# One query tile's scores issued ahead of the blend and rank sums, and dense keys in alternating row halves

## The chip, the cores and the metric

The kernel runs on one core of a Trainium2 chip. The metric is the device time of one execution in microseconds (us). Before the change the median of three runs was 14,005.83 us (13,984.07 to 14,025.32).

## The reference

The program is a small tower of token selection, attention and expert layers on 4 batches of 2,048 tokens with 64 features. The change lies in the last layer, an attention over a product-key memory with 8 heads:

```python
q = (x @ Wq).reshape(b, n, HEADS, DIM) * DIM ** (-0.5)
kv_scores, indices = _pk(x, Wq_pk, pk_keys)
k = jnp.einsum('bnhk,bnhkd->bnhd', kv_scores, keys_table[ind])
v = jnp.einsum('bnhk,bnhkd->bnhd', kv_scores, values_table[ind])
sim = jnp.einsum('bihd,bjhd->bhij', q, k)
sim = jnp.where(causal, sim, neg)
attn = jax.nn.softmax(sim, axis=-1)
out = jnp.einsum('bhij,bjhd->bhid', attn, v)
```

`_pk` picks, for each token and head, the 16 best of 64 x 64 = 4,096 table rows by the sum of two 64-way scores, and gives them softmax weights. Each token's key and value are weighted sums of those 16 rows. Then comes causal attention over the 2,048 tokens.

## The kernel before

The last layer is `mix_heads` (from L2106). Its work comes as 32 pairs of a batch and a head. A pair has four quads of four tiles of 128 tokens. There are two ways to make a quad's keys and values. For 20 pairs ("g", gathered) GpSimd gathers the 16 rows of each token by indirect transfers (L2272), ScalarE weights them (`part_up`, L2473, "spread") and VectorE sums them (L2708). For the other 12 ("d", dense) the weighted sum runs over the whole table: for each of 32 table tiles (`TILES`) a "piece" rebuilds the softmax weights W of 512 tokens, and TensorE multiplies them with the table tile, 128 rows x (64 key + 64 value) columns, which stands in `values`. There are 48 dense quads of 32 pieces, 1,536 pieces.

A piece k goes through these operations. `level(k)` on TensorE sums ranks into a PSUM bank (L2363); `lift(k)` on ScalarE makes V of it (L2515); `cross(k)` on TensorE adds up four matmuls (L2369, L2370); `grow(k)` on ScalarE takes the exp into W (L2519); `blend(k)` on TensorE accumulates `acc` (L2379). The bank is DX or the fourth bank of S; the pieces in the set `second` use the latter, never in a sub-step whose tile or next tile has depth 12 or more (`wide`). V and W exist once. After the 32 pieces of a quad VectorE divides `acc` into `stage` (`store`, L2737) and ScalarE copies that into the columns of `kvT["d"]`.

The attention takes one query tile n (128 tokens) in each sub-step s. Its depth (0 to 15) is its place in the sequence, so it needs depth + 1 tiles of keys, in chunks of 512. `scores(n)` on TensorE fills S[128 x up to 2,048] (L2330) and exists once, so it waits for the exp of tile n - 1. `peak(n)` on VectorE masks S and takes the row maximum (L2719), `attend(n)` on ScalarE takes the exp into `prob` (L2502), `flip` on TensorE transposes it (L2337), ScalarE copies that into `probT` (`take_flip`, L2511), `mixing` on TensorE multiplies it with the values (L2347), and VectorE scales the result into h (`scale`, L2728).

All engines run written-out loops over the sub-steps s, and each engine takes its own instructions in order. A sub-step holds three pieces, ten spread copies, one tile of attention and some rarer work that shares the PSUM tile T (`extras`: similarities, queries, key and value turns). TensorE's order at the head of a sub-step (L2423 to L2430) is: `onward` of the first piece, then `scores` of the next tile, then a wait for this tile's exp. `onward(k)` issues `blend(k - 1)` and `level(k)`, with level first if piece k uses the other bank than piece k - 1. Then for each chunk c come flip, cross, mixing, an extra, and `onward` of the next piece (L2431 to L2441). ScalarE's order (L2564 to L2587) is: attend, lift of the first piece, three spread copies, and then for each chunk take_flip, grow, an extra, three spread copies, lift of the next piece. VectorE's (L2739 to L2793) is: peak, store if a quad has ended with the first piece, scale of the tile before, and then the selection of the 16 best, ranks, and sums.

Key rows. The score matmuls contract 64 rows, half of the array. `kvT` holds keys in one half of its 128 rows and values in the other, and `qT` holds the queries in both halves. `key_rows` (L2243) says in which half a chunk's keys stand: for gathered pairs it alternates by chunk, for dense pairs it is always the lower half. For dense pairs the half follows from the column order of the table in `values`, which SyncE loads once for each of the 12 pairs in four transfers of eight table tiles (L2253 to L2262), each after the blends that last read these tiles.

Of the kernel before, what the change touches and what calls it, by code (L numbers as in the profile page):

```python
# [21 lines left out]
B, D, SEQ = 4, 64, 2048  # L22
# [1949 lines left out]
D_HEADS = [(b, n) for b in range(B) for n in range(GATHERED[b], HEADS)]  # L1972
# [3 lines left out]
QUAD = 4  # L1976
DQ, GQ = QUAD * len(D_HEADS), QUAD * len(G_HEADS)
QUADS = DQ + GQ
STEPS = QUAD * (QUADS + LAG) + 1
TILES = KEYS * KEYS // P  # L1980
# [94 lines left out]
def dense_quad(d):  # L2075

    return *D_HEADS[d // QUAD], d % QUAD


def first_piece(s):  # L2080

    return TILES * DQ * (s - PIECES_FROM) // (QUAD * QUADS)
# [23 lines left out]
def mix_heads(nc, table, h, hT, ident, ones, wsim, iota, wq, wo, mask, lanes, sel, counts, push, least):  # L2106
# [12 lines left out]
    def tile_at(s):  # L2119

        n = s - QUAD * LAG
        return n if 0 <= n < QUAD * QUADS else None
# [5 lines left out]
    def pieces(s):  # L2128

        return list(range(max(first_piece(s), 0), max(min(first_piece(s + 1), TILES * DQ), 0)))  # L2130
# [25 lines left out]
    second, spare = set(), False  # L2156
# [6 lines left out]
    def extras(s):  # L2163

        uses = []
        if made_at(s):
            kind, g = made_at(s)
            uses += [(x, kind, g) for x in (("q", "kv", "vo") if kind == "g" else ("q", "vo"))]
        if dense_picked(s, 5) is not None:
            uses += [("ranks", dense_picked(s, 5)), ("centred", dense_picked(s, 5))]  # L2170
        p, t = pick_at(s + 1)
        if t == 0:
            uses.append(("sim", p))
        if dense_picked(s, 7) is not None:
            uses.append(("inverse", dense_picked(s, 7)))
        return uses

    def chunks(s):

        return depth[tile_at(s)] // 4 + 1 if tile_at(s) is not None else 0  # L2180

    def turns(s):

        return max(chunks(s), len(pieces(s)), len(extras(s)))
# [9 lines left out]
    with Scope(nc, "l3m") as u:  # L2194
# [17 lines left out]
        values, centred = u.sb("values", [P, TILES, KV]), u.sb("centred", [P, QUAD, 2, KEYS])  # L2212
# [16 lines left out]
        grown, blended = u.sem("grown"), u.sem("blended")  # L2229
        staged, placed = u.sem("staged"), u.sem("placed")  # L2230
        tabled = [u.sem(f"tabled{i}") for i in range(4)]
# [2 lines left out]

        UNITS = QUAD * GQ
        PER_B = UNITS // B
        HEAD_PIECES = QUAD * TILES

        def arrived(unit):

# [1 line left out]

        def key_rows(kind, c):  # L2243

            return c % 2 * D if kind == "g" else 0

        def cols(kind, g):

# [3 lines left out]

        @block.sync  # L2253
        def _(sp):
            for head in range(len(D_HEADS)):
                b, n, _ = dense_quad(QUAD * head)
                src = table[n * KEYS * KEYS:(n + 1) * KEYS * KEYS].rearrange("(t p) d -> p t d", p=P)
                for i in range(4):
                    t = slice(i * TILES // 4, (i + 1) * TILES // 4)
                    if head:  # L2260
                        sp.wait_ge(blended, HEAD_PIECES * head - TILES + t.stop)
                    sp.dma_start(values[:, t], src[:, t]).then_inc(tabled[i], 16)  # L2262

        @block.gpsimd
        def _(pool):
# [14 lines left out]
        def _(pe):  # L2280
# [26 lines left out]
            def make_vo(kind, g):  # L2307
                base, n, c, lo = cols(kind, g)
                v = D - key_rows(kind, c)
                if kind == "d":  # L2310
                    pe.wait_ge(placed, g + 1)
                fresh_T("vo", kind, g)
                for t in range(QUAD):
                    at = c * CH + t * P
                    last = pe.matmul(T[:, t * D:(t + 1) * D], kvT[kind][v:v + D, at:at + P], wo[v:v + D, n, :],
                                     start=True, stop=True)
                last.then_inc(t_made, 1)

            def scores(n, behind):
                kind, g = kinds[n]  # L2320
                i, slot = depth[n], n // QUAD % 2
                t = n % QUAD
                if n:
                    pe.wait_ge(expd, n)
                if i >= 3 * QUAD and behind:
                    pe.wait_ge(grown, behind)
                pe.wait_ge(t_taken, T_at["vo", kind, g] + 1)
                for c in range(i // 4 + 1):
                    hi, k = min((i + 1) * P, (c + 1) * CH), key_rows(kind, c)
                    last = pe.matmul(S[:, c * CH:hi], qT[k:k + D, slot, t * P:(t + 1) * P],  # L2330
                                     kvT[kind][k:k + D, c * CH:hi], start=True, stop=True)
                last.then_inc(scored, 1)

            def flip(n, c):
                fresh_T("flip", n, c)
                for a in range(4 * c, min(4 * c + 4, depth[n] + 1)):
                    last = pe.transpose(T[:, (a % 4) * P:(a % 4 + 1) * P], prob[:, a * P:(a + 1) * P], ident[:])  # L2337
                last.then_inc(t_made, 1)

            def mixing(n, c):  # L2340
                kind, g = kinds[n]
                pe.wait_ge(t_taken, T_at["flip", n, c] + 1)
                if n >= 1 and c == 0:

                    pe.wait_ge(scaled, n)
                for a in range(4 * c, min(4 * c + 4, depth[n] + 1)):
                    last = pe.matmul(O[:, n % 2 * D:(n % 2 + 1) * D],  # L2347
                                     probT[:, (chunk0[n] + c) % 2, (a % 4) * P:(a % 4 + 1) * P], vo[kind][:, a, :],
                                     start=(a == 0), stop=(a == depth[n]))
                last.then_inc(mixed, 1)  # L2350
# [15 lines left out]
            def cross(k):  # L2366
                pe.wait_ge(lifted, k + 1)
                for i, x in enumerate((high, mid, tail)):
                    pe.matmul(bank(k), sel[:, k % TILES, :], x[:, k // TILES % 2, :], start=(i == 0), stop=False)  # L2369
                pe.matmul(bank(k), push[:], V[:], start=False, stop=True).then_inc(crossed, 1)  # L2370

            def blend(k):
                tile = k % TILES
                if tile % 8 == 0 and k % HEAD_PIECES < TILES:
                    pe.wait_ge(tabled[tile // 8], 16 * (k // HEAD_PIECES + 1))
                if tile == 0 and k:
                    pe.wait_ge(staged, k // TILES)
                pe.wait_ge(grown, k + 1)
                pe.matmul(acc[:], values[:, tile, :], W[:], start=(tile == 0),  # L2379
                          stop=(tile == TILES - 1)).then_inc(blended, 1)  # L2380

            def onward(k):
                if other(k):
                    level(k)
                if k >= 1:
                    blend(k - 1)
                if not other(k):
                    level(k)
# [16 lines left out]
            def extra(use):  # L2405
                if use[0] == "sim":
                    similarities(use[1])
                elif use[0] == "q":
                    make_q(*use[1:])
                elif use[0] == "kv":  # L2410
                    make_kv(*use[1:])
                elif use[0] == "vo":
                    make_vo(*use[1:])
                elif use[0] == "inverse":
                    spread_inverse(use[1])
                else:
                    turn_dense(*use)

            similarities(0)
            for s in range(STEPS):  # L2420
                n, nxt = tile_at(s), tile_at(s + 1)
                todo = pieces(s)
                if todo:  # L2423
                    onward(todo[0])
                elif pieces(s - 1):
                    blend(TILES * DQ - 1)
                if nxt is not None:
                    scores(nxt, max((k + 1 for k in second if k < first_piece(s)), default=0))
                if n is not None:
                    pe.wait_ge(expd, n + 1)  # L2430
                for c in range(turns(s)):  # L2431
                    if c < chunks(s):
                        flip(n, c)
                    if c < len(todo):
                        cross(todo[c])
                    if c < chunks(s):
                        mixing(n, c)
                    for use in extras(s)[c:c + 1]:
                        extra(use)
                    if c + 1 < len(todo):  # L2440
                        onward(todo[c + 1])  # L2441
# [494 lines left out]
```

## Time and profile before

| | |
|---|---|
| median of three runs | 14,005.83 us |
| the profiled execution, its own time | 13,975.63 us |
| its span, first to last instruction | 13,973.9 us |
| TensorE busy | 9,618.3 us, 69% |
| VectorE busy | 9,605.7 us, 69% |
| GpSimd busy | 7,029.9 us, 50% |
| ScalarE busy | 6,633.3 us, 47% |
| mean granted TensorE clock | 0.843 |

PE is TensorE's matmuls, PEld its weight loads, DVE VectorE, ACT ScalarE, POOL GpSimd, SP SyncE. A row of the timeline gives the start and the duration in us, engine, line, operation, the tile it writes and those that it reads, the shapes, and in brackets the idle time of the engine ahead of it with what ended that. Neighbouring instructions of one kind are merged (x8 is eight instructions). A float32 matmul of the program shows as two matmuls, so x8 for scores is four chunks. The tiles of the last layer carry the name l3m_ and the tile's own name. A row of waits gives the total in us, how many times, and the longest. PEclk is the granted clock as a share of 2.4 GHz.

### The profile page before, as it was taken

Reading aid. Unit: us, or ns where it says so; the run is one execution under the profiler, and the core shown is the slowest. Engines: PE = TensorE matmul, PEld = TensorE weight load, DVE = VectorE, ACT = ScalarE, POOL = GpSimd, SP = SyncE. Lnnn points to the kernel's source line nnn. Section 1 sums busy time; section 2 is a strip of 40 time slices with the busy share of each in tenths; the row PEclk is TensorE's granted clock in tenths of the full one; section 3 lists DMA queues with packets and bytes.
Section 4 is the critical chain, followed back from the end, with each engine's and each line's share of the span. In section 5 each row is a group of like instructions: output and inputs, shape, how many; then the busy total and the mean of one; then the engine's idle time right before and its main releaser. Section 6 shows DMA issues by size and latency. Waiting matters only on the chain.

```text
span 13973.9 us, 136161 instructions
## 1 busy us (share of the span) xinstructions
PE 9618.3 (69%) x37421; PEld 5073.4 (36%) x38012; DVE 9605.7 (69%) x22115; ACT 6633.3 (47%) x13997; POOL 7029.9 (50%) x5868
## 2 busy tenths in 40 slices
PE   1556455555545666278888888888888888888887
PEld 0343122222213123134444444444444444444444
DVE  3332988888883874776777777777777777767761
ACT  0111333333421012166666666666666666666663
POOL 3000566666660000176666666666666666656661
PEclk9655777777775777599999999999999999999996
DMA  1000222222220000011111111111111111111110
GB/s 25 1 15 3 92 103 97 97 98 97 99 94 10 12 8 6 23 51 49 46 47 46 46 47 46 46 45 51 42 49 43 50 43 48 47 46 45 48 46 18
DMA packets 288953, 672.57 MB, mean 48 GB/s; under 512 B 114114, under 2 KB 170993, under 8 KB 253786
## 3 DMA queue, kind: packets, MB, share of 16 engines
q0 software_dynamic: 168448, 338.54, 8.4%
q1 hardware_dynamic: 119818, 326.20, 6.7%
q8 instruction: 269, 4.41, 0.1%
q14 instruction: 418, 3.42, 0.1%
HBM read 647.53 MB, written 8.42 MB: 47 GB/s over the span
## 4 chain that ended last, share of the span: by engine, by line
PE 28%; ACT 14%; DVE 9%; issue 4%; DVEq 3%; another core or an unknown queue 0%; ACTq 0%
PE l3m_S L2330 6%; PE l3m_O L2347 5%; ACT l3m_spread L2473 5%; PE l3m_DX L2369 4%; ACT l3m_V L2515 2%; PE l3m_T L2337 2%; ACT l3m_prob L2502 2%; PE l3m_acc L2379 2%; PE l3m_S L2369 2%; DVEq L2645 1%; PE l3m_DX L2370 1%; DVE l3m_hot L2649 1%; DVE l3m_nmax L2719 1%; PE l3m_T L2297 1%; DVE l3m_hot L2646 1%
## 5 line engine op out<-in xcount | busy, mean ns | idle before, releaser
L2272 POOL DMA_INDIRECT l3m_got<-in_l_table,l3m_row x5120 | 5078.0, 992 | 2821.3 <-issue 1518.7
L2473 ACT ACTIVATE l3m_spread<-l3m_got,l3m_weight 128x128 f32<-128x128 f32 x5120 | 1927.7, 494 | 43.8 <-issue 42.8
L2379 PE MATMUL l3m_acc<-l3m_W,l3m_values 128*128 128x512 f32 x3072 | 1692.2, 633 | 212.1 <-ACT l3m_W L2519 189.9
L1262 POOL TENSOR_TENSOR m_mul<-m_st,m_wide_c 128x2048 f32<-128x2048 f32 x256 | 1157.5, 4522 | 149.3 <-DVE m_st L1415 143.0
L2728 DVE SCALAR_TENSOR_TENSOR tower_h<-l3m_O,l3m_pinv,tower_h 128x64 f32<-128x64 f32 x512 | 145.2, 284 | 1381.0 <-PE l3m_O L2347 1363.5
L2511 ACT ACTIVATE l3m_probT<-l3m_T 128x512 f32<-128x512 f32 (+3 forms) x1280 | 680.2, 531 | 745.5 <-PE l3m_T L2337 737.0
L1295 PE MATMUL m_W<-m_mul,tower_ident 128*128 128x512 f32 (+1 forms) x1536 | 839.4, 668 | 207.6 <-POOL m_mul L1262 206.7
L2519 ACT ACTIVATE l3m_W<-l3m_DX 128x512 f32<-128x512 f32 x971 | 579.8, 597 | 673.3 <-PE l3m_DX L2370 664.4
L1308 PE MATMUL m_W<-m_split,l1a_sel 128*128 128x512 bf16 x968 | 355.6, 451 | 777.4 <-DVE m_st L1415 757.8
L2347 PEld LDWEIGHTS l3m_O<-l3m_vo_g,l3m_probT 128*128 128x128 f32 x5440 | 752.1, 202 | 245.5 <-ACT l3m_probT L2511 171.8
L2347 PE MATMUL l3m_O<-l3m_vo_g,l3m_probT 128*128 128x64 f32 x5440 | 770.2, 284 | 60.0 <-ACT l3m_probT L2511 58.9
L2330 PE MATMUL l3m_S<-l3m_kvT_g,l3m_qT 64*128 64x512 f32 (+3 forms) x1600 | 515.9, 638 | 394.5 <-ACT l3m_prob L2502 393.6
L2337 PE MATMUL l3m_T<-tower_ident,l3m_prob 128*128 128x128 f32 x4352 | 774.8, 297 | 13.3 <-ACT l3m_vo_g L2494 5.7
L2337 PEld LDWEIGHTS l3m_T<-tower_ident,l3m_prob 128*128 128x128 f32 x4352 | 551.5, 152 | 617.8 <-issue 456.3
L2708 DVE TENSOR_REDUCE l3m_kv<-l3m_spread 128x128 f32<-128x2048 f32 x320 | 727.2, 2272 | 6.9 <-ACT l3m_spread L2473 6.8
L2379 PEld LDWEIGHTS l3m_acc<-l3m_W,l3m_values 128*128 128x128 f32 x3072 | 521.8, 194 | 477.3 <-ACT l3m_W L2519 409.8
L2719 DVE TENSOR_REDUCE l3m_nmax<-l3m_S 128x1 f32<-128x128 f32 (+15 forms) x512 | 661.1, 1291 | 39.4 <-issue 0.7
L2502 ACT ACTIVATE l3m_prob<-l3m_S,l3m_nmax 128x128 f32<-128x128 f32 (+15 forms) x512 | 590.9, 1154 | 189.6 <-DVE l3m_nmax L2719 189.0
L2515 ACT ACTIVATE l3m_V<-l3m_DX,l3k_least 128x512 bf16<-128x512 f32 x971 | 649.2, 669 | 61.4 <-PE l3m_DX L2363 49.4
L1405 DVE TENSOR_TENSOR m_W<-m_dtx,m_W 128x1024 f32<-128x1024 f32 x512 | 618.3, 1208 | 22.0 <-PE m_W L1308 21.4
L1415 DVE TENSOR_TENSOR_SCAN m_st<-m_dA,m_st,m_W 128x1024 f32<-128x1024 f32 x256 | 600.7, 2347 | 22.0 <-issue 2.7
L1415 DVE TENSOR_TENSOR_SCAN m_st<-m_dA,m_W 128x1024 f32<-128x1024 f32 x256 | 585.4, 2287 | 41.4 <-POOL m_mul L1262 5.4
(689 smaller groups left out, 20383.1 us busy)
## 6 DMA issues: line engine op xcount, KB each, us to landing
m_wide_c<-l1a_c SPq DMA_DIRECT2D x256, 1024.0 KB, 4.6
l3m_got<-in_l_table,l3m_row POOLq DMA_INDIRECT x5120, 2.5
l3m_values<-in_l_table SPq DMA_DIRECT2D x48, 512.0 KB
l0i_img<-in_l_x SPq DMA_DIRECT2D x4, 1024.0 KB, 8.1
l2r_x<-l2a_hT SPq DMA_DIRECT2D x8, 512.0 KB, 5.5
qp_inw<-in_q_inw SPq DMA_DIRECT2D x1, 2336.0 KB, 7.8
l_kept<-l0t_xt,l0t_row POOLq DMA_INDIRECT x128, 2.2
l1a_c<-m_mul SPq DMA_DIRECT2D x16, 128.0 KB, 2.5
```

The source lines that it names most:

```text
L1262: pool.tensor_tensor(mul[:, k % 2], st[:, k % 2], wide_c[:, k % CRING], ALU.mult).then_inc(multiplied, 1)
L1295: last = pe.matmul(W[:, 1, lo:hi], ident[:], mul[:, k % 2, lo:hi], start=(k == 0), stop=(k == 2 * DS - 1))
L1415: dve.tensor_tensor_scan(st[:, k % 2, half(hf, k)], dA[:, k % 2, half(hf, k)], W[:, 0, half(hf, k)], first, ALU.mult, ALU.add).then_inc(sw ...
L2272: pool.indirect_dma_start(got[:, unit % GOT, j, :], None, table, bass.IndirectOffsetOnAxis(ap=row[:, unit // QUAD % RING, unit % QUAD, j:j ...
L2330: last = pe.matmul(S[:, c * CH:hi], qT[k:k + D, slot, t * P:(t + 1) * P], kvT[kind][k:k + D, c * CH:hi], start=True, stop=True)
L2337: last = pe.transpose(T[:, (a % 4) * P:(a % 4 + 1) * P], prob[:, a * P:(a + 1) * P], ident[:])
L2347: last = pe.matmul(O[:, n % 2 * D:(n % 2 + 1) * D], probT[:, (chunk0[n] + c) % 2, (a % 4) * P:(a % 4 + 1) * P], vo[kind][:, a, :], start=( ...
L2369: pe.matmul(bank(k), sel[:, k % TILES, :], x[:, k // TILES % 2, :], start=(i == 0), stop=False)
L2379: pe.matmul(acc[:], values[:, tile, :], W[:], start=(tile == 0), stop=(tile == TILES - 1)).then_inc(blended, 1)
L2473: copy = act.activation(spread[:, unit % 2, :, j], got[:, unit % GOT, j, :], ACT.Copy, scale=weight[:, g % RING, t, j:j + 1])
L2502: act.activation(prob[:, 0:to], S[:, 0:to], ACT.Exp, bias=nmax[:, n % 2:n % 2 + 1], accum_out=psum[:, n % 2:n % 2 + 1]).then_inc(expd, 1)
L2515: act.activation(V[:], S[:, 3 * CH:] if k in second else DX[:], ACT.Relu, bias=least[:], scale=-1.0).then_inc(lifted, 1)
```

## The change

Two edits in `mix_heads`. In TensorE's loop, `scores` of the next tile moves ahead of `onward` of the first piece (and ahead of the last blend, at the end). And dense keys of chunks 1 and 2 of each pair go to the upper row half, those of chunks 0 and 3 stay in the lower: `values` is loaded with key and value columns swapped for these two quads. Quads 1 and 2 share a load, so there are three loads a pair, each of four quarters, and each quarter is now two transfers of 64 columns; each waits for the blends of the quad before, and the first blend of each quarter waits for its load.

```diff
         def key_rows(kind, c):
-            return c % 2 * D if kind == "g" else 0
+            return D if c in ((1, 3) if kind == "g" else (1, 2)) else 0
+
+        def table_load(d):
+            return 3 * (d // QUAD) + (0, 1, 1, 2)[d % QUAD]
...
-            for head in range(len(D_HEADS)):
-                b, n, _ = dense_quad(QUAD * head)
+            for d in range(DQ):
+                if d and table_load(d) == table_load(d - 1):
+                    continue
+                b, n, c = dense_quad(d)
                 src = table[n * KEYS * KEYS:(n + 1) * KEYS * KEYS].rearrange("(t p) d -> p t d", p=P)
+                k = key_rows("d", c)
                 for i in range(4):
                     t = slice(i * TILES // 4, (i + 1) * TILES // 4)
-                    if head:
-                        sp.wait_ge(blended, HEAD_PIECES * head - TILES + t.stop)
-                    sp.dma_start(values[:, t], src[:, t]).then_inc(tabled[i], 16)
+                    if d:
+                        sp.wait_ge(blended, TILES * (d - 1) + t.stop)
+                    sp.dma_start(values[:, t, k:k + D], src[:, t, 0:D]).then_inc(tabled[i], 16)
+                    sp.dma_start(values[:, t, D - k:2 * D - k], src[:, t, D:2 * D]).then_inc(tabled[i], 16)
...
-                if tile % 8 == 0 and k % HEAD_PIECES < TILES:
-                    pe.wait_ge(tabled[tile // 8], 16 * (k // HEAD_PIECES + 1))
+                if tile % 8 == 0:
+                    pe.wait_ge(tabled[tile // 8], 32 * (table_load(k // TILES) + 1))
...
                 todo = pieces(s)
+                if nxt is not None:
+                    scores(nxt, max((k + 1 for k in second if k < first_piece(s)), default=0))
                 if todo:
                     onward(todo[0])
                 elif pieces(s - 1):
                     blend(TILES * DQ - 1)
-                if nxt is not None:
-                    scores(nxt, max((k + 1 for k in second if k < first_piece(s)), default=0))
                 if n is not None:
                     pe.wait_ge(expd, n + 1)
```

## Rows read from the trace of the kernel before

**Rows 1.** Windows view, last stage: stretch, its length, busy us, PEclk, DMA share, GB/s.
```profile
6058.60:13942.40 7883.80, 6480.84 (x28769) 3571.34 (x29296) 5487.80 (x17479) 5139.22 (x12192) 4945.21 (x4991) 0.94 0.16 45
```

**Rows 2.** The page, part 4, chain that ended last by line, share of the span.
```profile
PE l3m_S L2330 6%; PE l3m_O L2347 5%; ACT l3m_spread L2473 5%; PE l3m_DX L2369 4%; ACT l3m_V L2515 2%; PE l3m_T L2337 2%; ACT l3m_prob L2502 2%; PE l3m_acc L2379 2%; PE l3m_S L2369 2%; DVEq L2645 1%; PE l3m_DX L2370 1%; DVE l3m_hot L2649 1%; DVE l3m_nmax L2719 1%; PE l3m_T L2297 1%; DVE l3m_hot L2646 1%
```

**Rows 3.** Waits of PE, ACT and DVE, last stage: total us, times, longest.
```profile
PE l3m_S L2330 <- ACT l3m_prob L2502: 528.2, 396, 7.1
...
ACT l3m_probT L2511 <- PE l3m_T L2337: 727.1, 615, 8.3
ACT l3m_W L2519 <- PE l3m_DX L2370: 638.3, 914, 2.0
...
ACT l3m_prob L2502 <- DVE l3m_nmax L2719: 189.0, 121, 7.4
...
DVE tower_h L2728 <- PE l3m_O L2347: 1349.3, 277, 18.1
DVE l3m_stage L2737 <- PE l3m_acc L2379: 261.5, 39, 11.2
```

**Rows 4.** Timeline, head of a gathered sub-step, next tile of depth 7.
```profile
9364.36 1.12 PE L2379 MATMUL l3m_acc<-l3m_W,l3m_values 128*128 128x512 f32 x2 [0.47 <-ACT l3m_W L2519]
9364.51 0.98 ACT L2502 ACTIVATE l3m_prob<-l3m_S,l3m_nmax 128x896 f32<-128x896 f32 x1
...
9365.49 0.68 ACT L2515 ACTIVATE l3m_V<-l3m_S,l3k_least 128x512 bf16<-128x512 f32 x1
...
9365.64 1.13 PE L2330 MATMUL l3m_S<-l3m_kvT_g,l3m_qT 64*128 64x512 f32 x4 [0.15 <-ACT l3m_prob L2502]
9366.06 1.09 ACT L2473 ACTIVATE l3m_spread<-l3m_got,l3m_weight 128x128 f32<-128x128 f32 x3
...
9366.70 0.66 PE L2337 MATMUL l3m_T<-tower_ident,l3m_prob 128*128 128x128 f32 x4
...
9367.19 0.38 PE L2369 MATMUL l3m_S<-l3m_high,l3k_sel 128*128 128x512 bf16 x1
...
9367.40 0.60 ACT L2511 ACTIVATE l3m_probT<-l3m_T 128x512 f32<-128x512 f32 x1 [0.24 <-PE l3m_T L2337]
...
9368.26 0.60 ACT L2519 ACTIVATE l3m_W<-l3m_S 128x512 f32<-128x512 f32 x1 [0.27 <-PE l3m_S L2370]
```

**Rows 5.** Timeline, head of a gathered sub-step, next depth 15; then the following head.
```profile
9999.50 1.99 PE L2330 MATMUL l3m_S<-l3m_kvT_g,l3m_qT 64*128 64x512 f32 x8 [1.45 <-ACT l3m_prob L2502]
...
10002.11 0.60 ACT L2511 ACTIVATE l3m_probT<-l3m_T 128x512 f32<-128x512 f32 x1 [1.10 <-PE l3m_T L2337]
...
10002.98 0.60 ACT L2519 ACTIVATE l3m_W<-l3m_DX 128x512 f32<-128x512 f32 x1 [0.27 <-PE l3m_DX L2370]
...
10016.04 1.08 PE L2379 MATMUL l3m_acc<-l3m_W,l3m_values 128*128 128x512 f32 x2
...
10016.95 0.38 PE L2363 MATMUL l3m_DX<-l3m_ranksT,l3k_sel 128*128 128x512 bf16 x1
...
10017.37 0.69 ACT L2515 ACTIVATE l3m_V<-l3m_DX,l3k_least 128x512 bf16<-128x512 f32 x1 [0.15 <-PE l3m_DX L2363]
```

**Rows 6.** Timeline, heads of two dense sub-steps, next depths 15 and 9.
```profile
9244.62 3.70 PE L2330 MATMUL l3m_S<-l3m_kvT_d,l3m_qT 64*128 64x512 f32 x8
...
9248.95 0.60 ACT L2511 ACTIVATE l3m_probT<-l3m_T 128x512 f32<-128x512 f32 x1 [2.67 <-PE l3m_T L2337]
9249.81 0.60 ACT L2519 ACTIVATE l3m_W<-l3m_DX 128x512 f32<-128x512 f32 x1 [0.27 <-PE l3m_DX L2370]
...
9761.45 2.41 PE L2330 MATMUL l3m_S<-l3m_kvT_d,l3m_qT 64*128 64x512 f32 x6 [0.36 <-ACT l3m_prob L2502]
...
9764.49 0.60 ACT L2511 ACTIVATE l3m_probT<-l3m_T 128x512 f32<-128x512 f32 x1 [1.53 <-PE l3m_T L2337]
```

**Rows 7.** DMA view, last stage: queue, packets, MB, share of 16 engines.
```profile
q1 hardware_dynamic: 45760, 23.07, 1.0%
```

**Rows 8.** Timeline of PE, scores behind a long wait.
```profile
9869.26 4.63 PE L2330 MATMUL l3m_S<-l3m_kvT_d,l3m_qT 64*128 64x512 f32 x5 [2.38 <-ACT l3m_prob L2502]
```

**Rows 9.** Windows of four sub-steps: two gathered of depth 11, two dense of depth 1.
```profile
9867.60:9889.40 21.80, 18.64 (x77) 12.06 (x80) 15.59 (x37) 10.86 (x25) 5.65 (x6) 0.77 0.06 16
10303.60:10318.60 15.00, 13.07 (x72) 8.06 (x72) 11.21 (x28) 10.47 (x24) 5.05 (x6) 1.00 0.16 49
9406.50:9417.50 11.00, 8.85 (x27) 4.09 (x29) 8.90 (x33) 7.37 (x21) 8.44 (x9) 0.84 0.20 56
10043.00:10054.90 11.90, 8.04 (x35) 3.96 (x37) 11.00 (x36) 8.87 (x23) 9.10 (x10) 1.00 0.19 55
```

More of the change, by code:

```diff
@@ L2236, in mix_heads @@
         PER_B = UNITS // B
-        HEAD_PIECES = QUAD * TILES
         def arrived(unit):
```

## The prediction

> **What bounds the kernel now.** I read the windows view first. The last stage, from the first softmax exp to the last, takes 7,884 us of the 13,974 us span, TensorE is busy 6,481 us of it and ScalarE 5,139 us, and the mean granted clock is 0.94 [rows 1]. All edits lie in it: 512 query tiles, so 7,884 / 512 = 15.4 us a sub-step. No engine is full, so I went on to the chain that ended last: it alternates between TensorE and ScalarE, and TensorE's scores (L2330) head its list with 6% of the span, 838 us [rows 2]. Nearly every score burst is therefore on the path. The waits view says what each one waits for: TensorE waits 528 us in 396 places for the exp of the current tile (L2502), which has to read the S bank before new scores may overwrite it. ScalarE waits 727 us for flipped probabilities (L2511). VectorE waits 1,349 us for the mixed output before it scales a tile, and ScalarE's exp waits for VectorE's maximum (L2719) only 189 us in 121 places [rows 3]. VectorE has room; the bound is the chain TensorE to ScalarE and back within a sub-step.
>
> What the order around the scores does can be read in one sub-step [rows 4]. The exp starts at 9364.51. Beside it TensorE runs the blend (9364.36, 1.12 us), and the rank sum ("level", L2363) is done too, since ScalarE's lift (L2515) starts at 9365.49, as soon as the exp is over. From there two strands run side by side: TensorE does scores (9365.64, 1.13 us) and flip (9366.70), ScalarE lift and three spread copies (to 9367.15). They meet at ScalarE's copy of the flip, 9367.40, which waited just 0.24 us.
>
> **The reorder.** Nothing is removed or added: 512 times the first blend and level are issued behind the scores instead of ahead of them. The scores start no earlier in most sub-steps, because the exp releases them either way. But TensorE is in order, so blend and level lose their cover, the exp; and ScalarE is in order, so lift waits for level, and the three spread copies, the flip's copy and grow (L2519) are queued behind lift. The two strands become one: scores, level, lift, spread copies, flip's copy.
>
> Level first. In the code, 390 of the 512 sub-steps with pieces change bank at their first piece; there `onward` puts level ahead of blend. In [rows 4] level would start where the flip does, 9366.70, take 0.38 us [rows 5], and lift would start at 9367.12. From lift's start to the end of the copies is 9365.49 to 9367.15, 1.66 us. The flip's copy comes at 9368.78 instead of 9367.40: 1.38 us late. TensorE does blend and flip in the meantime (0.91 us from blend's start to the next matmul [rows 5], 0.49 us from flip's start to the cross sums [rows 4]), so the cross sums start at 9368.3 and last 1.03 us; grow starts at 9369.4 instead of 9368.26, 1.14 us late. I take 1.2 us. What follows in the sub-step hangs on these two, so it shifts as a whole.
>
> Blend first, mostly at depths 12 to 15. From blend's start to lift's start is 10016.04 to 10017.37, 1.33 us. In the gathered sub-step of [rows 5] scores end at 10001.49 and blend starts 0.07 us before that; lift 10002.75, flip's copy 10004.41 instead of 10002.11, grow 10005.0 instead of 10002.98. I take 2.0 us.
>
> **Alternate row halves.** Four full chunks take 3.70 us for a dense tile, all in one half, and 1.99 us for a gathered one, whose chunks alternate [rows 5, 6]. So a second chunk in the other half rides along: (3.70 - 1.99) / 2 = 0.86 us for each. The new pattern (low, high, high, low) pairs chunks 0 with 1 and 2 with 3, like the gathered one. Per 16 dense tiles this saves four times 0.86 us at depths 8 to 11, about 2.1 us over depths 4 to 7 and 5.6 us over 12 to 15: 11.2 us, times 12 heads 134 us. It pays back part of the delay. Dense, depth 15 [rows 6]: scores end at 9246.61, lift 9247.87, flip's copy 9249.53 instead of 9248.95, and grow, 0.6 us on, 9250.13 instead of 9249.81: 0.3 to 0.6 us. Dense, depth 9: 2.41 us become 1.55, lift 9763.35, flip's copy 9765.01 instead of 9764.49, 0.5 us. I take 0.4 us for both.
>
> **The sum on the path.** By the next tile, 497 sub-steps have both pieces and scores: 243 gathered with level first at 1.2 us (292), 69 gathered with blend first at 2.0 us (138), 47 dense of depths 0 to 3 at 1.2 us (56), 138 other dense at 0.4 us (55): 541 us. Where the exp waits for VectorE, the shift is swallowed: at most the 189 us of [rows 3], at least nothing; each of the 121 takes at most its own length or the shift of 1.2 us, about 0.9 us, 110 us. What is late next everywhere else is the same chain.
>
> The last blend of a dense quad is the first piece in 16 of 48; there VectorE's store (L2737) waits for it with scale and the whole top-16 work queued behind. Store already waits 261 us [rows 3]; blend comes some 3.5 us later, 0 to 60 us in all. I take 20: of the 1,349 us of slack at scale some is left.
>
> The table loads go from 12 to 36, each in twice as many pieces, 288 transfers for 48. 44 loads now take 1.0% of sixteen DMA engines over the stage [rows 7], 1,261 engine-us, 1.8 us each on all sixteen. I take nothing: between the blend that frees a quarter and the one that needs it lie 24 pieces, 8 sub-steps, 123 us. SP does nothing else here. Without that cover 144 quarters at 3.6 us would cost 520 us; the lead excludes it.
>
> **The clock.** TensorE's idle time ahead of the scores, 528 us or 1.03 us a sub-step [rows 3], grows by what no longer covers it, about 1.3 us. After a wait of 2.38 us the scores at 9869.26 ran at the lower level (1.2 GHz) [rows 8], and that sub-step (gathered, depth 11) shows clock 0.77 and 21.8 us, against 15.0 us at 1.00 for another of that depth [rows 9]. Its half-clock part is 2 x 0.23 x 21.8 = 10.0 us, so a microsecond at half clock cost 0.68. A dense pair at depth 1 gives the other end: 11.0 us at 0.84, 11.9 us at 1.00, so -0.9 / (2 x 0.16 x 11.0) = -0.26. The middle is 0.21; I take 0.3, a little above it, since half the clock can hardly speed a sub-step up. Half-clock time is 2 x 0.06 x 7,884 = 946 us now; in proportion to the idle time, (1.03 + 1.3) / 1.03, it grows by about 1,190 us. That is an estimate from these rows: 350 us, between -300 and +800.
>
> The Trainium skill (TensorE: Matmul & The Clock Gate, "Loop structure matters more than you think") says that a loop that holds TensorE up between its matmuls runs them cold, and so speaks against this change. By that the 2.38 us row is what most sub-steps would come to look like; taken to its end it is the third rival.
>
> Sum: 541 - 110 + 20 + 350 = 801 us. The profiled execution took 13,975.6 us, which makes 14,777; the median before is 30 us above that execution, so 14,807, say 14,810 us. Ends: 541 - 189 - 300 = +52 and 541 + 60 + 800 = +1,401 us; range 14,100 to 15,450.
>
> **Rivals.**
> 1. Faster. The delayed lift is absorbed by waits that ScalarE has later anyway (727 us at the flip, 638 us and more at the cross sums [rows 3]), and in the 116 sub-steps where TensorE comes after the exp (512 less 396) the scores move up by about the blend (some 1.0 us), VectorE's maximum with them. Then 134 + 116 = 250 us are won: 14,006 - 250 = 13,756. It decides once the lift's delay costs less than 250 / 497 = 0.5 us a sub-step. Against it: the flip's wait is the strand lift would have to hide behind, and in [rows 4] it is 0.24 us; the exp, not the maximum, releases scores.
> 2. The halves don't take effect, as chunks 1 and 2 share a half and TensorE takes matmuls in order. Then dense sub-steps cost like gathered ones, 134 us more: 14,940, still inside the range. Against it: two pairs need only neighbours.
> 3. The clock falls at the head of nearly every sub-step, so that half the stage runs at 1.2 GHz: 3,942 - 946 = 3,000 us more at 0.3 is 900 us instead of the 350 in the sum: 15,360; at 0.45, 1,350 us: 15,810. For it: the 2.38 us row; against: the 11.0 us pair.
> 4. Delay and gain cancel: 14,006.
>
> **Chances.** Forecast with the second rival 0.74, third rival 0.12 (half of it above my range), fourth 0.04, faster 0.10. So the range leaves out about 0.2. A measurement of this kernel tells 0.3%, 42 us, from no change: faster 0.10, same 0.04, slower 0.86.
>
> **What would show it.** In the changed kernel's profile lift (L2515) should wait for level, some 1.2 us in 390 places and more in others, where it now hardly waits; the idle time ahead of the scores should double; dense bursts of four chunks should last 1.99 us; the mean clock should fall to about 0.88 ((946 + 1,190) / 8,685 is 25% at half clock); waits for VectorE's maximum should shrink. Wrong if lift's wait is there but the sub-step is no longer, if the clock stays at 0.94, or if blend waits for a table.

## The result: 6.7% slower

The changed kernel takes 14,943.8 us (median of 8 runs, 14,930.8 to 14,955.1), against 14,003.2 us before: a ratio of 1.0673 with a 95% interval of 1.0661 to 1.0684, or 941 us more. The profiled execution took 14,977.4 us, 1,002 us more than that of before. Everything that was lost was lost in the last stage: its first exp starts at 6,059.8 us as it did before (6,058.6), and from there to the last exp the kernel now needs 8,884 us instead of 7,884 us [rows 1].

The page of the changed kernel, part 1 and the chain by engine of part 4:

```profile
span 14975.6 us, 136511 instructions
...
PE 10029.2 (67%) x37423; PEld 5232.7 (35%) x38012; DVE 9604.9 (64%) x22115; ACT 6627.6 (44%) x13997; POOL 7009.3 (47%) x5868
...
PE 33%; ACT 17%; DVE 4%; issue 4%; another core or an unknown queue 2%; DVEq 1%; ACTq 0%
```

VectorE and ScalarE do the same work in the same busy time as before; TensorE is busy 411 us longer (10,029.2 less 9,618.3) with the same matmuls. 403 us of that lie in the last stage, and there the windows view (columns as in [rows 1]) shows a lower clock:

```profile
6059.80:14944.10 8884.30, 6884.23 (x28774) 3729.73 (x29299) 5486.77 (x17479) 5132.91 (x12192) 4925.01 (x4993) 0.86 0.17 46
```

The granted clock fell from 0.94 to 0.86. Added up over the stretches at half clock (1.2 GHz) in the two traces, the half-clock time within the last stage rose from 965 us to 2,416 us.

The waits of the changed kernel in the last stage answer to [rows 3] (scores are L2336 now, the exp L2508, lift L2521, level L2369, the flip's copy L2517, the maximum L2725):

```profile
PE l3m_S L2336 <- ACT l3m_prob L2508: 1111.0, 484, 6.9
...
ACT l3m_V L2521 <- PE l3m_DX L2369: 711.5, 311, 6.3
ACT l3m_V L2521 <- remote: 507.6, 148, 6.3
ACT l3m_probT L2517 <- PE l3m_T L2343: 365.0, 497, 5.3
ACT l3m_V L2521 <- PE l3m_S L2369: 347.8, 148, 4.4
...
ACT l3m_prob L2508 <- DVE l3m_nmax L2725: 89.5, 47, 4.8
...
DVE tower_h L2734 <- PE l3m_O L2353: 2128.8, 352, 14.4
DVE l3m_stage L2743 <- PE l3m_acc L2385: 463.1, 47, 15.5
```

Four readings. TensorE's wait for the exp doubled, 528 to 1,111 us. Lift, which had hardly waited, waits 711.5 + 507.6 + 347.8 = 1,567 us for level (in the row with "remote" the matmul it waited for is taken to be one whose record is missing). These rows hold the lifts of all pieces; the first lifts of the sub-steps alone waited 1,500 us in 497 places, 3.0 us each. The exp's wait for VectorE's maximum fell from 189 to 90 us, so about 100 us of the delay went into that wait. And VectorE waits longer in both of its places; it has even more room.

The same gathered sub-step as in [rows 5], timeline of the changed kernel, at full clock:

```profile
10511.59 1.99 PE L2336 MATMUL l3m_S<-l3m_kvT_g,l3m_qT 64*128 64x512 f32 x8 [1.19 <-ACT l3m_prob L2508]
...
10513.50 1.12 PE L2385 MATMUL l3m_acc<-l3m_W,l3m_values 128*128 128x512 f32 x2
...
10514.88 0.69 ACT L2521 ACTIVATE l3m_V<-l3m_DX,l3k_least 128x512 bf16<-128x512 f32 x1 [3.35 <-remote]
10515.47 1.08 ACT L2479 ACTIVATE l3m_spread<-l3m_got,l3m_weight 128x128 f32<-128x128 f32 x3
...
10516.36 0.62 ACT L2517 ACTIVATE l3m_probT<-l3m_T 128x512 f32<-128x512 f32 x1
10516.88 0.58 ACT L2525 ACTIVATE l3m_W<-l3m_DX 128x512 f32<-128x512 f32 x1
```

Counted from the start of the scores, the flip's copy comes at 4.77 us instead of 2.61 and grow at 5.29 instead of 3.48: 2.16 and 1.81 us late. The blend that used to stand ahead of the scores stands at 10513.50, behind them, and lift has to wait 3.35 us. And the dense sub-step of [rows 6]:

```profile
9662.50 1.99 PE L2336 MATMUL l3m_S<-l3m_kvT_d,l3m_qT 64*128 64x512 f32 x8 [1.18 <-ACT l3m_prob L2508]
...
9667.27 0.62 ACT L2517 ACTIVATE l3m_probT<-l3m_T 128x512 f32<-128x512 f32 x1
9667.79 0.58 ACT L2525 ACTIVATE l3m_W<-l3m_DX 128x512 f32<-128x512 f32 x1
```

Its four chunks take 1.99 us instead of 3.70, yet grow comes at 5.29 us instead of 5.19: in this sub-step the new order eats the whole gain of the halves. A third sub-step shows what else happened, timeline of TensorE, next tile of depth 6:

```profile
9782.96 1.84 PE L2336 MATMUL l3m_S<-l3m_kvT_g,l3m_qT 64*128 64x512 f32 x4 [3.01 <-ACT l3m_prob L2508]
...
9784.74 0.61 PE L2369 MATMUL l3m_DX<-l3m_ranksT,l3k_sel 128*128 128x512 bf16 x1
...
9785.14 1.77 PE L2385 MATMUL l3m_acc<-l3m_W,l3m_values 128*128 128x512 f32 x2
```

TensorE waited 3.01 us for the exp, and then level took 0.61 us instead of 0.38 and the blend 1.77 instead of about 1.1: the granted clock is 0.50 from 9783.3 to 9786.6 us and 1.00 before and after, so it fell just as the strand that everything waits for began.

### The profile page after: what moved, and what is told of

It is laid out like the page before. It is cut to its first block, busy times and chain, and to the rows that moved or that the text cites. A ratio compares the mean times of both kernels' runs of the same rounds, so it can differ in the third digit from the quotient of the medians.

```text
span 14975.6 us, 136511 instructions
## 1 busy us (share of the span) xinstructions
PE 10029.2 (67%) x37423; PEld 5232.7 (35%) x38012; DVE 9604.9 (64%) x22115; ACT 6627.6 (44%) x13997; POOL 7009.3 (47%) x5868
## 4 chain that ended last, share of the span: by engine, by line
PE 33%; ACT 17%; DVE 4%; issue 4%; another core or an unknown queue 2%; DVEq 1%; ACTq 0%
ACT l3m_spread L2479 6%; PE l3m_S L2336 6%; PE l3m_acc L2385 6%; PE l3m_O L2353 6%; PE l3m_DX L2375 4%; ACT l3m_prob L2508 4%; ACT l3m_V L2521 3%; PE l3m_S L2375 3%; PE l3m_T L2343 2%; PE l3m_DX L2376 1%; PE l3m_T L2303 1%; PE l3m_T L2296 1%; PE l3m_T L2321 1%; PE l3m_DX L2369 1%
## 5 line engine op out<-in xcount | busy, mean ns | idle before, releaser
L2385 PE MATMUL l3m_acc<-l3m_W,l3m_values 128*128 128x512 f32 x3072 | 1940.3, 718 | 108.8 <-ACT l3m_W L2525 73.7
L2336 PE MATMUL l3m_S<-l3m_kvT_g,l3m_qT 64*128 64x512 f32 (+3 forms) x1600 | 701.4, 838 | 713.4 <-ACT l3m_prob L2508 713.4
L2521 ACT ACTIVATE l3m_V<-l3m_DX,l3k_least 128x512 bf16<-128x512 f32 x971 | 651.6, 671 | 1123.4 <-PE l3m_DX L2369 711.5
L2343 PEld LDWEIGHTS l3m_T<-tower_ident,l3m_prob 128*128 128x128 f32 x4352 | 650.4, 165 | 732.8 <-issue 571.7
L2517 ACT ACTIVATE l3m_probT<-l3m_T 128x512 f32<-128x512 f32 (+3 forms) x1280 | 683.1, 534 | 380.9 <-PE l3m_T L2343 374.9
L2385 PEld LDWEIGHTS l3m_acc<-l3m_W,l3m_values 128*128 128x128 f32 x3072 | 623.7, 221 | 385.4 <-issue 171.8
L2725 DVE TENSOR_REDUCE l3m_nmax<-l3m_S 128x1 f32<-128x128 f32 (+15 forms) x512 | 661.1, 1291 | 39.4 <-issue 0.7
L2336 PE MATMUL l3m_S<-l3m_kvT_d,l3m_qT 64*128 64x512 f32 (+1 forms) x960 | 394.9, 789 | 398.1 <-ACT l3m_prob L2508 397.7
L2508 ACT ACTIVATE l3m_prob<-l3m_S,l3m_nmax 128x128 f32<-128x128 f32 (+15 forms) x512 | 589.4, 1151 | 89.6 <-DVE l3m_nmax L2725 89.5
L2375 PE MATMUL l3m_DX<-l3m_high,l3k_sel 128*128 128x512 bf16 x875 | 365.7, 418 | 388.2 <-ACT l3m_V L2521 386.0
```

The costliest lines, as they stand in the source:

```text
L2508: act.activation(prob[:, 0:to], S[:, 0:to], ACT.Exp, bias=nmax[:, n % 2:n % 2 + 1], accum_out=psum[:, n % 2:n % 2 + 1]).then_inc(expd, 1)
L2521: act.activation(V[:], S[:, 3 * CH:] if k in second else DX[:], ACT.Relu, bias=least[:], scale=-1.0).then_inc(lifted, 1)
```

## The experiments

The theory: the reorder puts in series what ran side by side (the strands), and leaves TensorE idle so long ahead of the scores that its clock falls; the halves give some of that back. The rivals: the clock alone, lift's wait alone, the table loads. The ratio of each run is to the kernel before on the same chip. The runs were made on several chips, on which before took between 13,982 and 14,008 us; so a difference of some 30 us between the medians of two runs tells nothing by itself. The time at half clock is that of the one profiled execution of each kernel.

| kernel | median us | ratio to before (95%) | us at half clock in the last stage |
|---|---|---|---|
| before | 14,003 | 1 | 965 |
| after | 14,944 | 1.0673 (1.0661 to 1.0684) | 2,416 |
| e1 halves only | 13,783 | 0.9846 (0.9830 to 0.9862) | 794 |
| e2 order only | 15,297 | 1.0923 (1.0905 to 1.0941) | 2,838 |
| e3 level, scores, blend | 14,645 | 1.0458 (1.0441 to 1.0476) | 1,988 |
| e4 after, copies ahead of lift | 14,906 | 1.0643 (1.0626 to 1.0661) | 2,411 |
| e5 after, filler matmuls | 14,412 | 1.0285 (1.0268 to 1.0302) | 862 |
| e6 halves only, filler matmuls | 13,762 | 0.9819 (0.9802 to 0.9835) | 582 |
| e7 blend, scores, level | 14,320 | 1.0222 (1.0205 to 1.0239) | 1,150 |
| e8 table loads only | 13,991 | 0.9989 (0.9980 to 0.9999) | 1,016 |
| e9 e7, copies ahead of lift | 14,173 | 1.0134 (1.0117 to 1.0151) | 1,214 |
| e10 e5, copies ahead of lift | 14,396 | 1.0294 (1.0277 to 1.0312) | 1,102 |
| e11 e3, filler matmuls | 14,224 | 1.0171 (1.0154 to 1.0188) | 899 |

### The two edits apart: e1, e2, e8

e1 is after with the two calls in their old order; e2 is before with them in the new order:

```diff
# e1, against after (e2 is the reverse, against before)
-                if nxt is not None:
-                    scores(nxt, ...)
                 if todo:
                     onward(todo[0])
                 elif pieces(s - 1):
                     blend(TILES * DQ - 1)
+                if nxt is not None:
+                    scores(nxt, ...)
```

> The order of before, with the dense keys in alternating halves and the threefold table loads. Strand theory (the reorder costs by putting scores, level, lift and copies in series): without the reorder only the gain of the halves is left, up to 134 us: 13,870 to 13,960 us, dense four-chunk bursts 1.99 us, half-clock time about as before (965 us). Rival, halves have no effect or the table loads cost what they win: 14,003 us or above. Rival, the loads are what costs: above 14,300 us.

> The order of after, with all dense keys in the lower half and one table load per pair. Strand theory: all of the loss and none of the gain, 14,944 + 134 = about 15,080 us or a little more. Rival, halves have no effect: 14,944 us. Rival, the table loads cost: below 14,944 us.

The halves alone win 218 us: 13,783 us, below the expected stretch and faster than either kernel. The order alone loses 1,294 us: 15,297 us, above what was expected. So the halves are worth 218 us under the old order and 353 us under the new one (15,297 less 14,944). A part of the reason is read from the lines view (count, busy us, mean ns of one matmul). Dense scores before, then e1, e2 and after:

```profile
L2330 PE MATMUL l3m_S<-l3m_kvT_d,l3m_qT 64*128 64x512 f32 (+1 forms) x958 | 459.3, 613 | 135.8 <-ACT l3m_prob L2502 134.6
```

```profile
L2336 PE MATMUL l3m_S<-l3m_kvT_d,l3m_qT 64*128 64x512 f32 (+3 forms) x958 | 291.6, 608 | 139.1 <-ACT l3m_prob L2508 138.4
```

```profile
L2330 PE MATMUL l3m_S<-l3m_kvT_d,l3m_qT 64*128 64x512 f32 (+1 forms) x958 | 634.6, 815 | 397.9 <-ACT l3m_prob L2502 397.5
```

```profile
L2336 PE MATMUL l3m_S<-l3m_kvT_d,l3m_qT 64*128 64x512 f32 (+3 forms) x958 | 394.1, 789 | 398.1 <-ACT l3m_prob L2508 397.7
```

The halves cut 168 us of TensorE time under the old order (459.3 to 291.6) and 240 us under the new (634.6 to 394.1), where the same matmul takes 815 ns instead of 613 on the mean and the kernel spends 2,838 us at half clock instead of 965. That is 72 us of the 135 us by which the two gains differ; the rest isn't traced.

e8 is before with the threefold loads in two pieces each, the columns staying where they were:

```diff
# e8, against before: lines L2253 to L2262 and L2374 to L2375 as in after, key_rows as before
+                    sp.dma_start(values[:, t, k:k + D], src[:, t, 0:D]).then_inc(tabled[i], 16)
+                    sp.dma_start(values[:, t, D - k:2 * D - k], src[:, t, D:2 * D]).then_inc(tabled[i], 16)
```

> Before, with three table loads for each dense pair in two pieces of 64 columns per quarter, but the columns in their old places. Theory: the loads have 24 pieces of lead and cost nothing, 14,003 us (within 0.3%). Rival, TensorE or the gathers are held up by them: 14,050 us or more.

13,991 us, 0.1% from before: the loads cost nothing that can be told. In after's page they land in 3.6 us, far less than the 123 us of lead:

```profile
l3m_values<-in_l_table SPq DMA_DIRECT2D x288, 256.0 KB, 3.6
```

### The clock: e5, e6, e11

Filler matmuls ahead of the scores fill a part of TensorE's wait for the exp. They multiply a tile of zeros (a second half of `push`) with constants and add the zeros to `acc`:

```diff
# e5, against after; e6: five of them, between onward and scores of e1
...
+                if nxt is not None and todo and (todo[0] - 2) % TILES != TILES - 1:
+                    for _ in range(8):
+                        pe.matmul(acc[:, 0:CH // 2], push[:, P:], sel[:, 0:2, :].rearrange("p t k -> p (t k)"),
+                                  start=False, stop=False)
                 if nxt is not None:
                     scores(nxt, ...)
```

> After, with eight matmuls of 256 bf16 columns (about 0.9 us at 2.4 GHz) ahead of the moved scores, where TensorE waits for the exp; they add zero times a constant to acc and change nothing else. Clock theory (a part of the loss is that TensorE's longer idle time ahead of the scores brings its clock down): half-clock time falls from 2,416 us towards 1,000 us, and at 0.3 to 0.68 us for each the time falls to 14,000 to 14,520 us. Strand theory alone (the order costs by what is queued behind what, the clock is a bystander): 14,944 us or a little above, as the matmuls hold up the scores where the exp comes early.

> The order of before with the halves of after (13,783 us), and five such matmuls between blend and level and the scores. Clock theory: half-clock time falls from 794 us to some 300 us, and the time to about 13,630 us. Rival: the matmuls (0.5 us) hold up the scores in the 130 or so sub-steps where TensorE comes after the exp, and the clock gives nothing: 13,783 to 13,850 us.

e5 takes 14,412 us, 532 us less than after, with more instructions on the busiest engine. The windows view of e5 and its wait for the exp:

```profile
6058.40:14365.30 8306.90, 6765.92 (x33147) 3823.64 (x33147) 5485.94 (x17479) 5098.39 (x12192) 4933.40 (x4991) 0.95 0.19 49
```

```profile
PE l3m_S L2337 <- ACT l3m_prob L2513: 722.1, 475, 9.4
```

The clock is 0.95. TensorE carries 3,864 filler matmuls, eight in each of 483 sub-steps (the counts of the two windows rows differ by more, as some 500 matmul records are missing in after), and is still busy 118 us less than in after. Half-clock time fell by 2,416 - 862 = 1,554 us, so a microsecond at half clock cost 532 / 1,554 = 0.34 us (0.37 by the two profiled executions, 14,977 and 14,398 us). Both theories hold in part: the clock is 532 us of the loss, and what is left, 14,412 - 13,783 = 629 us against e1 at nearly the same half-clock time (862 and 794 us), is the strands, with whatever the fillers themselves cost. The clock as the sole cause and the strands as the sole cause both fall.

In e6 half-clock time fell by 212 us only and the time by 21 us, 0.15%, which can't be told from nothing; the expected 13,630 us was not reached. At 0.34 us each the 212 us would have brought 72 us. So either the price of half clock is lower under the old order or the five fillers cost some 50 us; which of the two isn't shown. The 629 us of e5 may hold as much for its fillers. Under the old order there is little to win.

e11 puts the fillers into e3, below. 

> The kernel with level, scores, blend (14,645 us), and the eight matmuls ahead of the scores. Clock theory: half-clock time falls from 1,988 us to some 900 us, and at 0.34 us each the time by 370 us: 14,275 us, which leaves some 490 us over the halves alone (13,783 us) as the price of blend's place without the clock. Rival, the price of the clock differs with what it slows: 14,450 us or above.

14,224 us, 421 us less than e3 for 1,089 us less at half clock: 0.39 us each, near the 0.34 of e5. With the clock held, blend behind the scores costs 14,224 - 13,783 = 441 us.

### The strands: e3, e7, e4, e9, e10

In short form, without the conditions around the calls:

```diff
# e3, against after                      # e7, against after
-                scores; onward(todo[0])  -                scores; onward(todo[0])
+                level(todo[0])           +                blend(todo[0] - 1)
+                scores                   +                scores
+                blend(todo[0] - 1)       +                level(todo[0])
```

> The halves of after; at the head of a sub-step level of the first piece, then scores, then blend, so that lift no longer waits behind the scores but blend still does. Strand theory: flip comes a blend (0.9 us) late and the flip's copy with it, some 0.85 us x 497 = 420 us, less 134 us of the halves and some 80 us that VectorE's waits swallow, with some 150 us for the clock: about 14,350 us, lift's wait nearly gone. Rival, the clock alone costs (TensorE's idle time ahead of the scores, of whose growth blend is 0.9 of 1.3 us): about 14,650 us. Rival, lift's wait alone costs and blend is free behind the scores: about 13,880 us.

> The halves of after; blend back ahead of the scores, only level of the first piece behind them, so that lift and what is queued behind it wait for scores and level while blend keeps its cover. Strand theory: the flip's copy comes up to 1.2 us late in 497 sub-steps, some 490 us over 13,783 us with VectorE's waits taken off, and 50 to 100 us for the clock: about 14,350 us. Rival, blend's lost cover and the clock make the whole loss: about 13,850 us. With the 862 us of level, scores, blend over the same base the two parts would add up to more than the 1,161 us of after, since both run side by side.

e3 takes 14,645 us: lift hardly waits (51 and 18 us in all for the two banks), but 862 us are lost against e1. The expected 14,350 us was too low by the clock: half-clock time rose by 1,194 us (1,988 less 794), some 400 us at 0.34, where 150 us of cost had been allowed for it. e7 takes 14,320 us, close to the expected 14,350: 537 us over e1, with 356 us more at half clock (at 0.34 some 120 us), so about 417 us for lift's wait, if the price of e5 holds there. The two parts without the clock, 441 and about 417 us, add up to more than the 629 us of both, as they would if they ran side by side, TensorE's strand (scores, blend, flip) and ScalarE's (level, lift, copies).

e4, e9 and e10 move ScalarE's first three spread copies ahead of lift, in after, e7 and e5:

```diff
+                part_up(mine[0:share])
                 if todo:
                     lift(todo[0])
-                part_up(mine[0:share])
```

> After, with ScalarE's first three spread copies issued ahead of lift. Strand theory: the copies (1.09 us) run beside scores and level, and the flip's copy comes some 0.95 us sooner in 497 sub-steps, about 470 us: 14,470 us, and lift's wait for level shrinks by about 1 us each. Rival, the clock alone costs: the idle time ahead of the scores stays as it is, and so does the time, 14,900 us or above.

e4 takes 14,906 us, 38 us less than after, where 470 were expected. The timeline of the sub-step shown above, in e4:

```profile
10480.29 1.99 PE L2336 MATMUL l3m_S<-l3m_kvT_g,l3m_qT 64*128 64x512 f32 x8 [1.18 <-ACT l3m_prob L2508]
...
10483.59 0.69 ACT L2521 ACTIVATE l3m_V<-l3m_DX,l3k_least 128x512 bf16<-128x512 f32 x1 [2.38 <-PE l3m_DX L2369]
10484.18 0.59 ACT L2517 ACTIVATE l3m_probT<-l3m_T 128x512 f32<-128x512 f32 x1
...
10485.41 0.60 ACT L2525 ACTIVATE l3m_W<-l3m_DX 128x512 f32<-128x512 f32 x1 [0.64 <-PE l3m_DX L2376]
```

From the scores' start the flip's copy came at 3.89 us instead of 4.77, 0.88 us sooner, but grow at 5.12 instead of 5.29, 0.17 us sooner: it has to wait for cross, and cross for lift, whatever the copies do. This sub-step is one of those with blend first. Over all 512 sub-steps of the two traces, counted from the end of the exp, the flip's copy came 0.26 us sooner on the mean and grow 0.04 us. Where level comes first (376 sub-steps), the flip's copy gained 0.1 us: in 289 of them ScalarE was done with its copies in after already and waited for the flip. That part of the theory, that the copies queued behind lift carry the delay, fell. What is left of it is lift itself, through cross, and the flip on TensorE.

> The kernel with blend, scores, level (14,320 us), and ScalarE's first three spread copies ahead of lift. Two-strand theory (in after the flip is late by TensorE's strand scores, level, blend, flip and by ScalarE's strand lift, copies, each by about as much, so that shortening one alone gives nothing): here TensorE's strand has no blend, so the copies do pay; flip's copy comes some 0.8 us sooner, but grow still waits for cross behind lift, some 0.5 us late: 14,000 to 14,080 us. Rival (the copies are not on the path at all): 14,290 us or above.

> After with the eight matmuls ahead of the scores (14,412 us), and the spread copies ahead of lift. Two-strand theory: TensorE's strand is as long as before, 14,310 to 14,412 us. Rival (the lower clock alone kept the copies from paying in after): some 470 us less, 13,940 us.

e9 takes 14,173 us, 147 us less than e7 (123 us by the two ratios to before): with blend back ahead of the scores the copies pay something. It stayed above the expected stretch; against e1 it has 420 us more at half clock (some 143 us at 0.34), and the other 247 us would be 0.5 us in each of 497 sub-steps, the size of the delay of grow that was expected. That is a division worked out afterwards, not a test. e10 takes 14,396 us, within what can't be told from e5 (ratios 1.0294 and 1.0285): the copies give next to nothing while blend and flip stand behind the scores. Its half-clock time is 240 us longer than e5's, some 80 us at 0.34, which still leaves the 470 us of the rival far off. The lower clock was not what kept the copies from paying.

## Why the prediction was right, and where it was off

The forecast was 14,810 us, 801 us more; 941 us came, inside the range, and of the forecast sign. By its own terms:

- **The strands**, the total near, one step incomplete. Of the 801 us, 541 - 110 + 20 = 451 us were the sum on the path, in which the halves' 134 us were already taken off: 585 us for the order. Measured, e5 against e1: 629 us, with whatever the fillers cost in it. By the mean distance from one exp to the next in the traces of before and e5, gathered sub-steps with level first grew by 0.82 us (1.2 forecast, before what VectorE's waits swallow), those with blend first by 2.0 (2.0 forecast), dense ones by 0.55 (about 0.6 forecast). Where the prediction says that the two strands become one, through the spread copies, it left out that TensorE's own strand through blend and flip ends about as late: with the copies taken out of the way (e4, e10) the time changed by less than 0.3%. The two worked sub-steps came out near: 2.30 and 2.0 us were worked out for the gathered one and 2.16 and 1.81 measured; 0.58 and 0.32 for the dense one, 0.44 and 0.10 measured. The 110 us swallowed by VectorE's waits were 100 (189 to 90 us). Whether the longer wait of store (261 to 463 us) reached the end was not tried by itself.
- **The halves**, mechanism right, size off: 134 us forecast, 218 measured. The term was made of bursts at full clock. The trace of before has 459.3 us of dense score matmuls, of which e1 saves 168 us, and the half-clock time of e1 is 171 us shorter, at 0.34 another 58 us: 226 us. The two parts may overlap, as some of the 168 us are bursts at half clock; this division was not tested.
- **The clock**, mechanism right, size off: 350 us forecast, 532 measured. Half-clock time was to grow by 1,190 us and grew by 1,451; against e1, the kernel without the reorder, by 1,622. The price was taken as 0.30 and came out as 0.34 to 0.39 (e5, e11). That it was so near is luck: it is a choice between 0.68 and -0.26, and the two pairs of [rows 9] that give these differ in VectorE's work too (15.59 us busy against 11.21, 8.90 against 11.00), so they don't isolate the clock. Idle time ahead of the scores grew by 1.14 us a sub-step (528 to 1,111 us), about the 1.3 worked out; to let half-clock time grow in proportion to it was what fell short. The Trainium skill (TensorE: Matmul & The Clock Gate, "Loop structure matters more than you think"), cited there, says that the loop around the matmuls decides whether they stay at the fast clock; its bad example is a long wait for a DMA ahead of each. The trace agrees for these shorter waits for the exp: with 583 us more of them, the last stage ran 1,451 us longer at the lower clock.
- **The table loads**, nothing forecast, nothing that can be told measured (e8).

The errors go both ways: 801 - 84 (halves) + 182 (clock) + 44 (strands) = 943 us. That this meets the 941 is no further evidence, as the three measured terms are differences of the same medians. The error of the halves took away about half of that of the clock, so a part of the hit is chance. The ends of the forecast's sum, +52 and +1,401, give 14,058 and 15,407 us, some 40 us below the range as stated; the measured time is far from both.

Of the rivals, the first (faster) fell: lift's delay was not absorbed. That e1, the halves without the reorder, comes near its 13,756 us (13,783) doesn't bear it out, since 116 us of its gain were to come from the reorder. The second, 14,940 us, is the measured time to 4 us and fell all the same: dense bursts take 1.99 us and e1 wins 218 us. The number alone would have spoken for it. The third did not come: the clock is 0.86, not the 0.75 of half a stage at half clock. One sign was badly put: the first lift's wait, foretold at 1.2 us, is 1,500 / 497 = 3.0 us a sub-step, since the wait runs from the exp's end and only a part of it is a delay of what follows.

## What to carry to other kernels

In this kernel, an instruction that has to wait for another engine anyway should have ahead of it, on its in-order engine, all the work that is ready and that a third party waits for; put behind, that work loses its cover and makes everything queued behind its consumer late. Read from the wait that ends last: scores that already started with the end of the exp gained nothing from being first. And of two edits in one change, time each alone; here one was worth 1.5% and the other cost 9.2%.

## What the hardware showed

Matmuls of a tile of zeros with constants, about 1.0 us of them ahead of the scores in each of 483 sub-steps, held TensorE's clock: half-clock time went from 2,416 to 862 us, and 532 us of device time came back although TensorE is the busiest engine of the stage. Where the waits were shorter (e6) five of them gave 21 us, which can't be told from nothing. Two 64-row matmuls in different halves of the array ran almost entirely beside each other (1.99 us for four chunks, 3.70 in one half), in the order low, high, high, low too. The halves-only kernel, 13,783 us, beats both kernels.
